# Three layer norms with one reciprocal per step in a vision-transformer tower: a new division of work and a new step order

### What does this kernel compute?

```python
h = layernorm(patches(x) @ w_proj + b_proj) * gamma + beta      # norm 0
hn = (h - mean(h)) / sqrt(var(h) + eps)                         # norm 1
qkv = hn @ w_qkv                                                # 12 heads of 16 channels
q, k = q / norm(q, over tokens), k / norm(k, over tokens)
D_inv = 1 / (N + q * sum_over_tokens(k))
y = sum over tokens of (v * kT) ... * (q * kT * D_inv)          # per channel: no token-token product
h = h + y @ w_proj + b_proj
f = (h - mean(h)) / sqrt(var(h) + eps)                          # norm 2
pooled = mean_over_tokens(f)
scores = relu(pooled @ w1.T) @ w2.T                             # 3072 features per image
mask = top_768(softmax(scores))
out = h + (relu(f @ w_mfc.T) * mask) @ w_ffn.T
```

### What was edited?

All in the first stage, unless said otherwise:

- The statistics of the three norms of one step (images n - 1, n - 2 and n - 6) are gathered in one tile, and one square root pair, one reciprocal of six columns and one product (shift = -mean/sd) serve all three.
- hn, the output of the second norm, is written by ACT as scale * h + bias; before, DVE wrote it.
- The output of the third norm is not written in this stage any more. Pooling is a product of the raw sums h with 1/sd; the sum of the shifts over the tokens comes from one product with a tile of ones after the last image and is added then. 1/N moves to the router's relu.
- The sum h + attention goes to a new tile of two buffers, fresh, and a DMA copies it to resid.
- POOL forms the attention's denominators (four small products), which DVE did.
- ACT copies both parts of the transposed hn in one instruction of 128 x 392 in place of three; the low part of w_qkv's last 64 rows has its own tile.
- vq and k2 have two buffers; the order of the steps on every engine is new, and the pipeline is 8 images deep on DVE and PE in place of 6.
- The second stage normalises with the kept 1/sd and shift.

The core of the diff:

```diff
 # SyncE
-            load_x(2, 0)
...
+            def copy_fresh(m, p):
+                sp.wait_ge(resid_ready, m + 1)
+                sp.dma_start(image(m), fresh[0:HALF, p, :, :]).then_inc(fresh_copied[p], 16)
+
+            def step1(n, p, i, on):
+                if on(9):
+                    copy_fresh(n - 9, 1 - p)
+                if on(0) and not (isinstance(n, int) and n < 2):
+                    load_x(n, p)
+                if p == 1 and on(3):
...
 # POOL
+            def sum_products(m):
...
+                pool.tensor_tensor(sqsk[:, :], sums[:, 0, :], sums[:, 1, :], ALU.mult).then_inc(sqsk_ready, 1)
+                pool.wait_ge(squares_ready, m + 1)
+                pool.tensor_tensor(roots_in[:, :], squares[:, 0, :], squares[:, 1, :],
+                                   ALU.mult).then_inc(roots_in_ready, 1)
+            def denominators(m):
+                pool.wait_ge(roots_ready, m + 1)
...
+                pool.tensor_tensor(denom[:, 0, :], roots[:, 0, :], sqsk[:, :], ALU.add).then_inc(denom0_ready, 1)
+                pool.wait_ge(denom0_ready, m + 1)
+                pool.tensor_tensor(denom[:, 1, :], denom[:, 0, :], roots[:, 1, :],
+                                   ALU.mult).then_inc(denom_ready, 1)
             def step1(n, p, i, on):
+                if on(3):
+                    affine(n - 3)
                 if on(0):
                     low_x(n, p)
-                if on(2):
-                    affine(n - 2)
+                if on(5):
+                    sum_products(n - 5)
+                    denominators(n - 5)
 # ACT
+            def sqrt_of_var(c):
+                act.wait_ge(ln_mv, c)
...
+                nc.scalar.activation(sd[0:HALF, 0, :], mv[0:HALF, 0, :, 1], ACT.Sqrt, bias=eps[0:HALF, 0:1])
+                nc.scalar.activation(sd[0:HALF, 1:3, :], mv[0:HALF, 1:3, :, 1], ACT.Sqrt,
+                                     bias=eps[0:HALF, 1:2]).then_inc(ln_sd, 1)
+            def normalise_h1(m, c):
+                act.wait_ge(ln_ready, c)
...
+                    last = nc.scalar.activation(hn[0:HALF, h, :], image(m)[:, h, :], ACT.Identity,
+                                                scale=ln[0:HALF, 1, h, 0:1], bias=ln[0:HALF, 1, h, 1:2])
             def step1(n, p, i, on):
-                if on(1):
-                    high_x(n - 1, 1 - p)
+                if on(0):
+                    high_x(n, p)
                 if on(4):
-                    sqrt_of_var(1, n - 4)
-                if on(3):
-                    sqrt_of_var(0, n - 3)
+                    copy_hnT(n - 4)
                 if on(5):
-                    attention_sums(n - 5)
-                if on(7):
-                    sqrt_of_var(2, n - 7)
+                    attention_sums(n - 5, 1 - p)
+                if p == 1 and on(3):
+                    high_tab(i - 1)
+                if on(2) or on(7):
+                    sqrt_of_var(n - 1)
                 if on(5):
                     attention_roots(n - 5)
-                if on(4):
-                    copy_hnT(n - 4)
-                if p == 1 and on(3):
-                    high_tab(i - 1)
+                if on(3):
+                    normalise_h1(n - 3, n - 1)
 # DVE
+            def invert(c):
+                dve.wait_ge(ln_sd, c)
...
+                nc.vector.reciprocal(ln[0:HALF, :, :, 0], sd[0:HALF, :, :]).then_inc(ln_rs, 1)
+                dve.wait_ge(ln_rs, c)
+                nc.vector.scalar_tensor_tensor(out=ln[0:HALF, :, :, 1], in0=mv[0:HALF, :, :, 0], scalar=-1.0,
+                                               in1=ln[0:HALF, :, :, 0], op0=ALU.mult,
+                                               op1=ALU.mult).then_inc(ln_ready, 1)
             def step1(n, p, i, on):
+                if on(6):
+                    add_attention(n - 6, p)
                 if on(2):
                     collect(1, n - 2, stream(n - 2), h1_ready)
                 if on(1):
                     collect(0, n - 1, embedded(1 - p), embed_done)
...
+                if on(6):
+                    collect(2, n - 6, summed(p), resid_ready)
+                if on(1) or on(6):
+                    aggregate(n, [k for k, lag in ((1, 2), (0, 1), (2, 6)) if on(lag)], collected(n))
+                if on(7):
+                    keep_pooled(n - 7)
+                if on(4):
+                    attention_products(n - 4, p)
+                if on(3):
+                    low_hnT(n - 3)
...
+                    attention_result(n - 5, 1 - p)
                 if p == 0 and on(2):
                     low_tab(i - 1)
+                if on(1) or on(6):
+                    invert(n)
+                if on(1):
+                    normalise_embedded(n - 1, 1 - p, n)
                 if on(6):
+                    keep_ln(n - 6, n)
 # PE
             def step1(n, p, i, on):
+                if on(3):
+                    transpose_normalised(n - 3)
                 if on(0):
                     embed(n, p, 0)
+                if p == 1 and on(0):
+                    transpose_tab(i)
+                if on(7):
+                    pool_tokens(n - 7, 1 - p)
+                if on(0):
+                    embed(n, p, 1)
+                if on(5):
+                    project(n - 5, 1 - p)
                 if on(3):
                     qkv(n - 3)
-                if p == 1 and on(0):
-                    transpose_tab(i)
-                if on(6):
-                    pool_tokens(n - 6)
-                if on(0):
-                    embed(n, p, 1)
-                if on(2):
-                    transpose_normalised(n - 2)
-                if on(4):
-                    project(n - 4, p)
...
+            for h in range(2):
+                last = nc.tensor.matmul(ps[:, CROSS, 0:B], all_ones[0:HALF, :], ffn_ln[0:HALF, :, h, 1],
+                                        start=(h == 0), stop=(h == 1))
+            last.then_inc(shift_done, 1)
+            pe.wait_ge(pooled_ready, 1)
```

More of the change, by code:

```diff
@@ L113, in vit_tower @@
         wq_al = sb("wq_al", [P, 3 * E], F16)
-        wq_b = sb("wq_b", [P, 3 * E], F16)
+        wq_bh = sb("wq_bh", [P, 3 * E], F16)
+        wq_bl = sb("wq_bl", [P, 3 * E], F16)
         work = sb("work", [P, 4 * N * JH], F16)
@@ L127, in vit_tower @@
         lower = sb("lower", [P, P])
-        mean_col = sb("mean_col", [P, 1])
-        eps = sb("eps", [P, 3])
+        all_ones = sb("all_ones", [P, P])
+        eps = sb("eps", [P, 2])
         stats = sb("stats", [P, 3, 2, 6])
@@ L137, in vit_tower @@
         hn = sb("hn", [P, 2, E])
[L138 to L144, removed]
+        fresh = sb("fresh", [P, 2, 2, E])
+        hnT_h = sb("hnT_h", [P, 2, N], F16)
+        hnT_l = sb("hnT_l", [P, 2, N], F16)
+        ffn_ln = sb("ffn_ln", [P, B, 2, 2])
         q_s = sb("q_s", [P, 2, N])
-        k2 = sb("k2", [P, 2, N])
+        k2 = sb("k2", [P, 2, 2, N])
         act_junk = sb("act_junk", [P, 4, N])
-        vq = sb("vq", [P, 2, N])
+        vq = sb("vq", [P, 2, 2, N])
         sums = sb("sums", [P, 2, 2])
@@ L234, in vit_tower @@
         embed_done = sem("embed_done")
[L235 to L238, removed]
+        ln_stats = sem("ln_stats")
+        ln_mv = sem("ln_mv")
+        ln_sd = sem("ln_sd")
+        ln_rs = sem("ln_rs")
+        ln_ready = sem("ln_ready")
+        ffn_ln_kept = sem("ffn_ln_kept")
+        fresh_copied = [sem(f"fresh_copied{p}") for p in range(2)]
+        shift_done = sem("shift_done")
+        pooled_ready = sem("pooled_ready")
         z1_ready = sem("z1_ready")
@@ L323, in vit_tower @@
         N_WTOK, N_WQ, N_WEIGHTS = 7, 4, 10
-        LAG1 = 6
+        LAG1 = 8
+        LAST_LN = B + 5
         LAG2 = 4
@@ L420, in store_tab @@
                 sp.dma_start(table[bass.ds(c * CHUNK, CHUNK), :], tab_rows[:, :]).then_inc(tab_out, 16)
-            load_x(2, 0)
[L423 to L431, removed]
+            def copy_fresh(m, p):
[7 more added lines that the diff above has]
+                if p == 1 and on(3):
+                    if not isinstance(i, int) or i > 1:
+                        store_tab(i - 2)
+                    load_tab(i - 1)
+            over_images(sp, 2, 9, step1)
             store_tab(B // 2 - 1)
@@ L489, in low_x @@
                                    ALU.subtract).then_inc(x_l_ready, 1)
+            def sum_products(m):
+                pool.wait_ge(sums_ready, m + 1)
+                at_least(pool, denom_ready, m)
+                pool.tensor_tensor(sqsk[:, :], sums[:, 0, :], sums[:, 1, :], ALU.mult).then_inc(sqsk_ready, 1)
[4 more added lines that the diff above has]
+                pool.wait_ge(roots_ready, m + 1)
+                pool.wait_ge(sqsk_ready, m + 1)
+                at_least(pool, coef_ready, m)
+                pool.tensor_tensor(denom[:, 0, :], roots[:, 0, :], sqsk[:, :], ALU.add).then_inc(denom0_ready, 1)
+                pool.wait_ge(denom0_ready, m + 1)
+                pool.tensor_tensor(denom[:, 1, :], denom[:, 0, :], roots[:, 1, :],
```

(152 more changed lines are left out.)

68 lines of the change are left out of this document (37 added, 31 removed).

### Where does the old version spend its time?

One profiled execution on the slowest core, in us unless ns is written; L12 is line 12 of the kernel. 1 busy time (PEld: TensorE's weight loads), 2 busy tenths in 40 slices (PEclk: granted clock), 3 DMA queues, 4 the chain that ended last, 5 costly groups with the idle time before them and its releaser, 6 DMA issues.

```text
span 1335.0 us, 40577 instructions
## 1 busy us (share of the span) xinstructions
PE 1129.5 (85%) x13280; PEld 1053.9 (79%) x13280; DVE 1134.5 (85%) x3693; ACT 761.5 (57%) x2325; POOL 730.7 (55%) x630
## 2 busy tenths in 40 slices
PE   3899999999999999999761115999999999999998
PEld 2788888888888888888740114999999999999998
DVE  3799999999999999999848897778888788877884
ACT  3566666666666666666513412555555555555654
POOL 3655555555554555555200005777777777777773
PEclk9999999999999999999855555999999999999999
DMA  8666566566567567555000003655555555555553
GB/s 174 152 155 140 119 147 147 118 139 150 120 135 158 118 131 161 120 128 121 14 0 0 0 0 95 171 167 171 167 165 167 169 169 167 166 168 169 168 170 107
DMA packets 152054, 173.77 MB, mean 130 GB/s; under 512 B 27626, under 2 KB 133492, under 8 KB 152020
## 3 DMA queue, kind: packets, MB, share of 16 engines
q1 hardware_dynamic: 127444, 97.82, 33.0%
q0 software_dynamic: 24576, 75.52, 19.5%
HBM read 158.93 MB, written 14.35 MB: 130 GB/s over the span
## 4 chain that ended last, share of the span: by engine, by line
DVE 34%; issue 33%; POOL 17%; DMA 6%; PE 4%; DVEq 2%; SPq 2%; ACT 1%; POOLq 0%; ACTq 0%
POOL arena L513 17%; DVE stats L720 7%; DMA arena<-ffn_table,index 6%; DVE hn L743 4%; DVE tab_rows L840 3%; DVE arena L924 2%; DVE mv L728 2%; DVE resid L795 1%; DVE vq L756 1%; DVE sqsk L759 1%; DVE rs L734 1%; DVE hnT_al L821 1%; DVE index L1054 1%; DVE yT_b L787 1%; DVE vq L757 1%
## 5 line engine op out<-in xcount | busy, mean ns | idle before, releaser
L513 POOL DMA_INDIRECT arena<-ffn_table,index x384 | 390.9, 1018 | 268.9 <-DVE index L1054 159.5
L488 POOL TENSOR_TENSOR work<-arena,work 128x1568 f16<-128x1568 f32 x64 | 202.6, 3166 | 182.2 <-ACT work L537 182.2
L1136 PE MATMUL ps<-wtok_h,work 128*98 128x192 f16 x1024 | 256.5, 250 | 22.3 <-POOL work L488 18.9
L1137 PE MATMUL ps<-wtok_l,work 128*98 128x192 f16 x1024 | 253.7, 248 | 0.0
L1138 PE MATMUL ps<-wtok_h,work 128*98 128x192 f16 x1024 | 253.7, 248 | 0.0
L679 ACT ACTIVATE work<-ps 128x392 f16<-128x392 f32 x192 | 95.4, 497 | 198.3 <-PE ps L1159 125.6
L1346 PE MATMUL ps<-arena,work 128*98 128x192 f16 x768 | 189.9, 247 | 2.1 <-DVE work L1078 0.9
L1348 PE MATMUL ps<-arena,work 128*98 128x192 f16 x768 | 189.1, 246 | 0.0
L1347 PE MATMUL ps<-arena,work 128*98 128x192 f16 x768 | 189.0, 246 | 0.0
L671 ACT ACTIVATE work<-ps 128x768 f16<-128x768 f16 x192 | 148.6, 808 | 15.9 <-PE ps L1319 11.9
L1136 PEld LDWEIGHTS ps<-wtok_h,work 128*98 128x98 f16 x1024 | 128.9, 126 | 23.9 <-issue 19.4
(11 more groups left out here) (213 smaller groups left out, 3671.8 us busy)
## 6 DMA issues: line engine op xcount, KB each, us to landing
arena<-in_x_dram SPq DMA_DIRECT2D x384, 196.0 KB, 4.1
out_dram<-final SPq DMA_DIRECT2D x64, 147.0 KB
arena<-ffn_table,index POOLq DMA_INDIRECT x384
ffn_table<-tab_rows SPq DMA_DIRECT2D x32, 144.0 KB, 1.9
wm_in<-in_L_ffn_w_mfc_dram SPq DMA_DIRECT2D x32, 72.0 KB, 2.0
wf_a<-in_L_ffn_w_proj_dram SPq DMA_DIRECT2D x32, 48.0 KB, 1.9
wf_b<-in_L_ffn_w_proj_dram SPq DMA_DIRECT2D x32, 24.0 KB, 2.1
lo_T<-in_L_tok_w_proj_dram SPq DMA_DIRECT2D x6, 96.0 KB
```

The costliest lines, as they stand in the source:

```text
L488: pool.tensor_tensor(x_l[0:KX, p, :, :, :], by_pairs(p), x_h[0:KX, p, :, :, :], ALU.subtract).then_inc(x_l_ready, 1)
L513: pool.indirect_dma_start(gathered[g][:, s, :], None, table, bass.IndirectOffsetOnAxis(index[g % 2][:, s:s + 1], 0)).then_inc(rows_in[g], 16)
L1136: nc.tensor.matmul(o, x_h[0:KX, p, j // 2, half, j % 2], wtok_h[0:KX, j, :], start=(j == 0), stop=False)
L1137: nc.tensor.matmul(o, x_h[0:KX, p, j // 2, half, j % 2], wtok_l[0:KX, j, :], start=False, stop=False)
```

### What were the times without the change?

| | before |
|---|---|
| time, median of 3 runs | 1337.63 us (1335.64 to 1339.22) |
| the profiled execution's own time | 1336.83 us |
| span in the profile | 1335.0 us |
| DVE busy | 1134.5 us (85% of the span) |
| PE (TensorE) busy | 1129.5 us (85%) |
| ACT busy | 761.5 us (57%) |
| POOL busy | 730.7 us (55%) |

### What did the forecast say?

The prediction took TensorE's unchanged work, with VectorE's work plus waits close by, to bound a first-stage step near 9 us. 1337.6 - 38 (steps) + 7 (drain and shifts) gave about 1306 us, between 1280 and 1332.

### Faster or slower?

| | before | after |
|---|---|---|
| time, median of 5 runs each | 1337.62 us | 1345.11 us (1341.29 to 1346.63) |
| the profiled execution's own time | 1336.83 us | 1345.11 us |
| span in the profile | 1335.0 us | 1343.3 us |
| DVE busy | 1134.5 us (85%) | 937.3 us (70%) |
| PE busy | 1129.5 us (85%) | 1143.6 us (85%) |

What follows compares the result with a forecast made beforehand.

Steps and rivals of the forecast that it cites:

- VectorE paced the kernel before: First stage: VectorE, busy 97.6 of 100 us over ten images, sets the pace; a step takes a little under 10 us.
- it would need 6.5 to 7 us a step once relieved: First stage: the change takes about 3 us of a step off VectorE, which left alone would need 6.5 to 7 us.
- TensorE's unchanged work sets a floor near 9.0 us a step: First stage: TensorE's work is unchanged, so a step ends near 92.5% of the present one, 9.0 us.
- a round of VectorE, POOL and VectorE again: First-stage step's end: z, POOL's affine, next statistics; VectorE's 6.5 to 7 us plus some 2 us of waits comes near 9 us.
- I take 9.1 to 9.2 us for a step, so 0.6 us by 64 images, 38 us won: First stage: each step falls to 9.1 to 9.2 us, 0.6 us less, winning 38 us over 64 images.
- The term for the drain, 7 us: End of first stage: two more steps of drain and adding the shifts to the pooled sums give 7 us back.
- The way to a slower kernel that was named: First stage: VectorE, ScalarE, POOL rounds, two handovers longer, make a step 10 us, ending at 1360 us; chance of slower 0.11.

### Why the prediction failed

The main cause: in the new order TensorE stands about 0.7 us in every step ahead of the projection, because VectorE can begin the row of operations that ends in y, the attention's result, only when TensorE's pooling is done, and the pooling stands behind half the embedding. Moving the pooling ahead of the embedding, and nothing else, took the kernel from 1345.1 to 1300.9 us. With that wait in place the relief of VectorE was worth 9 us in the steps, and a later start (the eleventh image 8.75 us later) and a longer drain (10.6 us from the last image to the end of the stage) took more than that. Whether it would have done as well to let VectorE take the pooled sums behind y, with TensorE's order as it was, was not tried.

- That VectorE paced the kernel before (busy 97.6 us in 100) fits the runs, and that it would need 6.5 to 7 us a step once relieved was about right: it is busy 66.1 us in 100 after, 6.4 us of a step of 9.75.
- That TensorE's unchanged work sets a floor near 9.0 us a step was right: with the pooling ahead, TensorE was busy throughout and two steps took 17.97 us. The figure itself came out by luck: it was 92.5%, TensorE's busy share, of a step taken as about 9.75 us, which is what a tenth of VectorE's 97.6 us gives. The step was 9.92 us, of which 92.5% is 9.18; the share that counts was 8.99 of 9.92, 91%.
- That a round of VectorE, POOL and VectorE again (z written, gamma and beta applied, statistics taken) comes near the floor was of no account: VectorE's wait for POOL was still there (13.3 us in 100) in the run at 8.99 us a step.
- The step that failed is "I take 9.1 to 9.2 us for a step, so 0.6 us by 64 images, 38 us won". It was reached by adding up the work of each engine and one round between two of them. The new order of each engine's steps stood in the diff, but was not laid beside the others. A step took 9.75 us, and 53 of them won 9.3 us: what the sum left out was TensorE's wait for VectorE's y, 0.7 us in every step. With the pooling ahead they took 475.5 us in place of 526.0, 50 us won and more than the 38 of the forecast. That this run's 1300.9 us lies near the forecast 1306 is therefore in part luck, since its start and drain cost 16 us where the forecast had 7.
- The term for the drain, 7 us, was too small: it is 10.6 us longer. By the traces the last product for q, k, v ends 7.8 us later, counted from the start of POOL's work on the last image (51.4 us behind it in place of 43.6). It led a step of the drain before; now it stands behind the projection, for which TensorE waits 3.5 us in each of three steps there. The rest behind it takes 2.8 us more. Putting q, k, v ahead of the projection, with the load of the second stage's table rows issued earlier too, gave a drain of 67.0 us in place of 70.9. But with nothing changed except that ScalarE copied the router's weights w2 one step earlier, which leaves TensorE's order as it was, it was 68.6 us, so how much of the 4 us the order gave stays open; the remainder was not tried.
- The start was missing from the sum. It came 8.75 us later, and two things that moved in the new order account for it: ScalarE's copy of w2 went behind the third image, and the load of the table rows, one for every two images, went behind the odd image's load. Undoing the first alone left 1344.3 us, since TensorE then stood 4.2 us for the other; undoing both took 14.3 us off, to 1330.8 us, 0.4% under the kernel before, with steps as long as in the changed kernel. The table's load is the larger part: with q, k, v ahead of the projection, moving that load alone brought the eleventh image from 114.4 to 105.9 us, while undoing the copy alone brought it from 114.8 to 113.7.
- The way to a slower kernel that was named, a round of waits that makes a step 10 us, had the right kind and the wrong engines: it was not VectorE, ScalarE and POOL but TensorE and VectorE, and the step was 9.75 us.

The stand for y has a twin. With q, k, v put ahead of the projection and nothing else, TensorE no longer waited for y, but reached the table's rows before their load had landed, and the kernel took 1337.3 us. With that load issued earlier as well it took 1293.5 us, at 9.0 us a step. So two cures that share no edit both bring the step to TensorE's floor.

### What carries over to other kernels?

When a change relieves the pacing engine and also reorders every engine, write the new orders side by side and follow each wait through one step: here a pooling of 0.85 us, placed two microseconds too late on TensorE, held back a row of 2.5 us on VectorE and ate most of the gain. When one wait is removed and the time hardly falls, look for the next arrival of the same engine before the theory is dropped; with q, k, v ahead of the projection the table's load came 1 us too late, while with the pooling ahead, at the same length of step, it landed 1 us early. The traces show why it may be so: SyncE, which issues the load in its own order, stood 19.9 us in 100 for a sum that the exchange had made late, and 2.9 with the pooling ahead, which also puts 0.85 us of TensorE's work before the rows are read. Neither of the two was tried by itself. Start and drain of a deeper pipeline belong in the sum, and the start can be read from what is issued behind what.

### What was unexpected of the hardware?

In the run with projection and q, k, v exchanged, a stand of about one microsecond (0.91 us listed, before the matmul at 310.67) was followed by some 3.5 us at the lower granted clock (0.61 and 0.54 over two stretches of 2 us), beginning about 1.8 us behind the stand. The same run has 17 such stands for the table's rows from 130 to 600 us. Behind 8 of them the granted clock fell in this way (0.50 to 0.61 from 2 to 4 us behind the stand); behind the other 9, as long (0.91 us at 291.55, 1.15 us at 349.69), it read 1.00. Of the pairs of steps that begin ahead of the transposition, those without a stand took 18.0 to 18.1 us, those with a stand alone 18.9 to 19.4, and those with the lower clock behind it 20.6 to 21.5. In the kernel before, too, stands of up to 0.9 us, once in two steps, left the granted clock at 1.00. What tells the two kinds apart these runs do not show. The Trainium skill, page "TensorE: Matmul & The Clock Gate", section "Part 1: The HAM clock gate (the "warmup" mystery)", says that the clock has only two rates, the lower being the default that activity lifts; the spacing of matmuls in that run, 0.16 us against 0.08, agrees with two rates.
